# Three attention layers, one core: the order of issues, of engine work and of three PSUM banks

**Profiler page.** One profiled execution on the slowest core, in us unless ns is written; L12 is line 12 of the kernel. 1 busy time (PEld: TensorE's weight loads), 2 busy tenths in 40 slices (PEclk: granted clock), 3 DMA queues, 4 the chain that ended last, 5 costly groups with the idle time before them and its releaser, 6 DMA issues. The chain is left out here.

```text
span 3029.7 us, 66563 instructions
## 1 busy us (share of the span) xinstructions
PE 2752.4 (91%) x20128; PEld 2457.8 (81%) x20128; DVE 2437.9 (80%) x7209; ACT 2362.9 (78%) x6600; POOL 1805.6 (60%) x1550
## 2 busy tenths in 40 slices
PE   8999999999988899899898898898989998989886
PEld 7888888888877788788787788888888887888875
DVE  6999999999877778778787777787777787877775
ACT  7999999999976677777776677677777776777764
POOL 3777766666655656655555556656555555555554
PEclk9999999999999999999999999999999999999997
DMA  2111111111157766766776766767767667677674
GB/s 89 35 35 36 35 35 36 35 35 35 42 176 232 209 211 217 218 209 213 218 220 210 234 209 216 212 215 216 219 204 217 216 210 218 211 219 221 208 216 164
DMA packets 383585, 500.40 MB, mean 165 GB/s; under 512 B 58112, under 2 KB 345728, under 8 KB 382848
## 3 DMA queue, kind: packets, MB, share of 16 engines
q1 hardware_dynamic: 383232, 496.16, 53.3%
HBM read 219.24 MB, written 201.33 MB: 139 GB/s over the span
## 5 line engine op out<-in xcount | busy, mean ns | idle before, releaser
L557 POOL TENSOR_TENSOR probs<-probs,recs 128x1024 f32<-128x1024 f32 x288 | 545.8, 1895 | 794.4 <-DVE recs L1048 794.4
L764 ACT ACTIVATE split<-pj,bc 128x256 fp32r<-128x256 f32 x576 | 241.5, 471 | 522.3 <-issue 398.2
L779 ACT ACTIVATE probs<-logits,nmax 128x256 f32<-128x256 f32 x1152 | 575.5, 504 | 65.3 <-DVE turned_sb L1056 59.0
L1056 DVE STREAM_TRANSPOSE turned_sb<-probs 128x512 f32<-128x512 f32 x576 | 605.0, 1090 | 9.3 <-DMA turned<-turned_sb 6.1
L1026 DVE SCALAR_TENSOR_TENSOR split<-pj,bc,split 128x256 fp32r<-128x256 f32 x576 | 248.3, 473 | 321.4 <-ACT split L764 318.8
L772 ACT ACTIVATE stack<-split 64x768 fp32r<-64x768 f32 x576 | 485.8, 843 | 3.4
L76 PE MATMUL pj<-xt_hi,w_lo 128*128 128x256 f32 x1728 | 483.3, 280 | 3.1 <-DVE xt_lo L1020 3.1
L78 PE MATMUL pj<-xt_hi,w_hi 128*128 128x256 f32 x1728 | 482.4, 279 | 0.0
L77 PE MATMUL pj<-xt_lo,w_hi 128*128 128x256 f32 x1728 | 482.3, 279 | 0.0
L1035 DVE CUSTOM_DVE_ANT_0 logits<-s,mask 128x256 f32<-128x256 f32 x1152 | 438.6, 419 | 1.4
L1452 PE MATMUL pt<-pt_copy,v 128*64 128x256 f32 x1536 | 220.3, 409 | 195.9 <-issue 193.8
(11 more groups left out here) (118 smaller groups left out, 7590.1 us busy)
## 6 DMA issues: line engine op xcount, KB each, us to landing
turned<-turned_sb SPq DMA_DIRECT2D x288, 512.0 KB, 5.2
pt_copy<-turned SPq DMA_DIRECT2D x288, 512.0 KB, 4.5
stack<-split SPq DMA_DIRECT2D x576, 128.0 KB, 4.4
y<-out SPq DMA_DIRECT2D x128, 384.0 KB, 4.9
x<-y SPq DMA_DIRECT2D x96, 384.0 KB, 4.7
x<-x SPq DMA_DIRECT2D x32, 384.0 KB, 3.1
adj<-adj SPq DMA_DIRECT2D x128, 64.0 KB, 4.5
w_whole<-att_w SPq DMA_DIRECT2D x3, 2304.0 KB, 10.9
```

The costliest lines, as they stand in the source:

```text
L557: pool.tensor_tensor(probs[:, heads, :, :].rearrange("p h t n -> p (h t) n"), probs[:, heads, :, :].rearrange("p h t n -> p (h t) n"), rec ...
L779: last = act.activation(probs[:, (HEADS * u + h) % 4, t, :], logits[:, h % 2, t, :], ACT.Exp, scale=-1.0, bias=nmax[:, u, h, t:t + 1], acc ...
L1056: last = dve.transpose(turned_sb[b][:, :, :].rearrange("p k (z h q) -> p k z h q", z=NT, h=2 * NT)[:, :, kt], probs[:, 2 * b:2 * b + 2, :, ...
```

**Timings so far.**

| what | value |
|---|---|
| time, median of 3 | 3040.04 us (3033.63 to 3040.24) |
| the profiled execution | 3031.44 us, span 3029.7 us |
| PE busy | 2752.4 us (91%) |
| DVE busy | 2437.9 us (80%) |
| ACT busy | 2362.9 us (78%) |
| POOL busy | 1805.6 us (60%) |
| scratch write (turned<-turned_sb), 288 of them | 5.2 us from issue to landing |
| read back (pt_copy<-turned), 288 of them | 4.5 us from issue to landing |
| stack<-split, 576 of them | 4.4 us from issue to landing |

**Reference program.**

```python
def layer(x, Wq, bq, Wk, bk, Wv, bv, Wf, bf, adj):      # x: (32, 256, 384)
    q, k, v = (_heads(x @ W + b) for W, b in ((Wq, bq), (Wk, bk), (Wv, bv)))   # (32, 6, 256, 64)
    scores = jnp.einsum('bhqd,bhkd->bhqk', q, k) / np.sqrt(64)
    probs = jax.nn.softmax(scores + jnp.where(adj, 0.0, NEG)[:, None], axis=-1)
    ctx = jnp.einsum('bhqk,bhkd->bhqd', probs, v)
    return ctx.transpose(0, 2, 1, 3).reshape(32, 256, 384) @ Wf + bf
```

**Patch.** The issuing engine's slot goes from `move(cur,2)`, `fetch(prev,0)`, `lay(prev,1)`, `fetch(prev,1)`, store, `lay(prev,2)`, `fetch(prev,2)`, `move(new,0)`, load, `lay(cur,0)`, `move(new,1)` to `fetch(prev,0)`, `lay(prev,2)`, `move(cur,2)`, `fetch(prev,1)`, store, `lay(cur,0)`, `fetch(prev,2)`, `move(new,0)`, load, `lay(cur,1)`, `move(new,1)`. The write of the second pair of heads moves into the slot before. VectorE's, ScalarE's, GpSimd's and TensorE's slots are put in another order: VectorE turns pair 0 after the fourth head's maximum, makes the low part of the third chunk of Q and K one slot later, and takes the statistics per tile of tokens. In the banks, `back0` and `x1` change places, and TensorE's waits follow that. No operation on data is added or taken away. The same moves in the crossing from the first layer are cut from the diff here.

```diff
@@ -257,7 +257,7 @@
         X, QK = (0, 1), (2, 3, 4)
         HI_STEPS = len(X) + len(QK)
         CROSSING_BANKS = (dict(x0=0, x1=1, qk0=1, v0=0, qk1=1, v1=0, qk2=1), dict(x0=0, x1=1, qk0=0, qk1=1, qk2=0))
-        BANK_ORDER = ("v0", "x0", "v1", "x1", "back0", "back1", "qk0", "qk1", "qk2")
+        BANK_ORDER = ("v0", "x0", "v1", "back0", "x1", "back1", "qk0", "qk1", "qk2")
 
         def split_of(half, u, k):
 
@@ -380,24 +380,26 @@
                 sp.dma_start(pt_sb[:, c, :, :], turned_dram[c].rearrange("b p n -> p b n")).then_inc(fetched[c], 16)
 
             def slot(new, cur, prev, old, stored):
+                if prev:
+                    fetch(*prev, 0)
+                    lay(*prev, 2)
                 if cur:
                     move(*cur, 2)
                 if prev:
-                    fetch(*prev, 0)
-                    lay(*prev, 1)
                     fetch(*prev, 1)
                 if stored:
                     store(*stored)
                 elif prev == first:
                     g_store(*g_odd)
-                if prev:
-                    lay(*prev, 2)
+                if cur:
+                    lay(*cur, 0)
+                if prev:
                     fetch(*prev, 2)
                 if new:
                     move(*new, 0)
                 if cur:
                     load_again(*cur)
-                    lay(*cur, 0)
+                    lay(*cur, 1)
                 if new:
                     move(*new, 1)
                 if new and new[1] and new[0] % HALVES == 2 and layer_of(new[0]) + 1 < LAYERS:
...
@@ -572,14 +575,13 @@
                     normalise(*prev, 2)
                 if cur:
                     normalise(*cur, 0)
+                if new:
+                    make_mask(*new, prev)
+                if cur:
+                    add_output_bias(*cur, layer_of(cur[0]))
+                    normalise(*cur, 1)
                 if old:
                     inverse_std(*old, EPS)
-                if cur:
-                    add_output_bias(*cur, layer_of(cur[0]))
-                    normalise(*cur, 1)
-                if new:
-                    make_mask(*new, prev)
-                if old:
                     layer_norm(*old)
                 if new:
                     part = 2 * (new[0] % HALVES) + new[1] - 8
@@ -787,7 +789,6 @@
 
             def slot(new, cur, prev, old):
                 if old:
-                    high_ct(*old, 1, layer_of(old[0]))
                     high_ct(*old, 2, layer_of(old[0]))
                 if cur:
                     own_rows(*cur, 1)
@@ -801,23 +802,23 @@
                 if new:
                     high_xt(*new, 1)
                 if cur:
+                    exp(*cur, 2)
                     own_rows(*cur, 2)
-                    exp(*cur, 2)
+                    exp(*cur, 3)
                 if new:
                     high_qk(*new, 0, layer_of(new[0]))
-                if cur:
-                    exp(*cur, 3)
-                if new:
+                    high_qk(*new, 1, layer_of(new[0]))
                     own_rows(*new, 0)
-                    high_qk(*new, 1, layer_of(new[0]))
                 if cur:
                     exp(*cur, 4)
+                if prev:
+                    high_ct(*prev, 0, layer_of(prev[0]))
+                if cur:
+                    exp(*cur, 5)
+                if prev:
+                    high_ct(*prev, 1, layer_of(prev[0]))
                 if new:
                     high_qk(*new, 2, layer_of(new[0]))
-                if prev:
-                    high_ct(*prev, 0, layer_of(prev[0]))
-                if cur:
-                    exp(*cur, 5)
 
             def crossing():
                 g_relu(*g_odd, 0)
@@ -1066,56 +1067,57 @@
                 dve.wait_ge(back_made, at(NT, half, u, t + 1))
                 dve.tensor_tensor(mix[:, t, :], bank(half, u, f"back{t}")[:, 0:D], residual[u][:, t, :], ALU.add).then_inc(back_read, 1)
 
-            def statistics(half, u):
-                for t in range(NT):
-                    dve.wait_ge(back_read, at(NT, half, u, t + 1))
-                    dve.bn_stats(stats[:, t, :], mix[:, t, :]).then_inc(bn, 1)
-                for t in range(NT):
-                    held(dve, bn, at(NT, half, u, t + 1), passed)
-                    dve.bn_aggr(mv[:, t, :], stats[:, t, :]).then_inc(aggr, 1)
+            def statistics(half, u, t):
+                dve.wait_ge(back_read, at(NT, half, u, t + 1))
+                dve.bn_stats(stats[:, t, :], mix[:, t, :]).then_inc(bn, 1)
+                held(dve, bn, at(NT, half, u, t + 1), passed)
+                dve.bn_aggr(mv[:, t, :], stats[:, t, :]).then_inc(aggr, 1)
 
             def slot(new, cur, prev, old):
-                if old:
-                    low_ct(*old, 1, layer_of(old[0]))
                 if cur:
                     mask_and_max(*cur, 0)
+                    low_qk(*cur, 2, layer_of(cur[0]))
                 if old:
                     low_ct(*old, 2, layer_of(old[0]))
+                if prev:
+                    turn(*prev, 2)
+                if cur:
+                    mask_and_max(*cur, 1)
                 if new:
                     low_xt(*new, 0)
-                if cur:
-                    mask_and_max(*cur, 1)
-                if prev:
-                    turn(*prev, 2)
-                if new:
-                    low_xt(*new, 1)
                 if cur:
                     mask_and_max(*cur, 2)
                     invert(*cur, 0)
                 if old:
                     add_back(*old, 0)
-                if cur:
-                    mask_and_max(*cur, 3)
+                if new:
+                    low_xt(*new, 1)
                 if old:
                     add_back(*old, 1)
-                    statistics(*old)
+                if cur:
+                    mask_and_max(*cur, 3)
+                    turn(*cur, 0)
+                    invert(*cur, 1)
+                if old:
+                    statistics(*old, 0)
                 if new:
                     low_qk(*new, 0, layer_of(new[0]))
                 if cur:
-                    invert(*cur, 1)
                     mask_and_max(*cur, 4)
-                    turn(*cur, 0)
+                if old:
+                    statistics(*old, 1)
+                if cur:
+                    mask_and_max(*cur, 5)
                 if new:
                     low_qk(*new, 1, layer_of(new[0]))
                 if cur:
-                    mask_and_max(*cur, 5)
                     turn(*cur, 1)
-                if new:
-                    low_qk(*new, 2, layer_of(new[0]))
                 if prev:
                     low_ct(*prev, 0, layer_of(prev[0]))
                 if cur:
                     invert(*cur, 2)
+                if prev:
+                    low_ct(*prev, 1, layer_of(prev[0]))
 
             def crossing():
                 g_maximum(*g_odd, 0)
...
@@ -1367,10 +1368,10 @@
                 if (half, u) == second:
                     pe.wait_ge(v_read, at(NT, *first, NT))
                     pe.wait_ge(pj_read, split_of(*first, QK[2]))
-                elif t == 0:
+                elif half and t == 0:
                     pe.wait_ge(pj_read, split_of(half, u, QK[1]) - HI_STEPS)
                 elif half:
-                    pe.wait_ge(v_read, at(NT, half, u, 1 - NT))
+                    pe.wait_ge(pj_read, split_of(half, u, X[0]))
                 if t == 0:
                     pe.wait_ge(x_loaded[u], half * 32 + 32)
                 for c in range(DC):
@@ -1381,14 +1382,16 @@
                 if chunk == 0:
                     pe.wait_ge(w_split, weights_split(layer))
                     pe.wait_ge(pj_read, split_of(half, u, X[1]))
+                    if half:
+                        pe.wait_ge(v_read, at(NT, half, u, 1 - NT))
+                        pe.wait_ge(back_read, at(NT, half, u, 1 - 3 * NT))
                 elif (half, u) == first:
                     pe.wait_ge(pj_read, split_of(half, u, QK[chunk - 1]))
                 elif (half, u) == second:
                     pe.wait_ge(pj_read, split_of(half, u, (X[1], QK[0])[chunk - 1]))
-                else:
-                    pe.wait_ge(back_read, at(NT, half, u, chunk - 3 * NT))
-                    if chunk == 2:
-                        pe.wait_ge(v_read, at(NT, half, u, 0))
+                elif chunk == 2:
+                    pe.wait_ge(v_read, at(NT, half, u, 0))
+                    pe.wait_ge(back_read, at(NT, half, u, 2 - 3 * NT))
                 hi, lo = w_hi[layer % 2], w_lo[layer % 2]
                 cols = slice(chunk * P, (chunk + 1) * P)
                 for m in (Q, K):
@@ -1412,12 +1415,11 @@
                                    first=c == 0, last=c == DC - 1)
                 last.then_inc(v_made, 1)
 
-            def make_back(half, u, t, new, cur, layer):
+            def make_back(half, u, t, cur, layer):
                 if t == 0:
                     pe.wait_ge(ct_split, at(DC, half, u, DC))
```

(51 more changed lines are left out.)

**Effect.** The edit saved 8.5% of the run time.

The changed kernel takes 2779.87 us (median of 4 runs, 2774.75 to 2786.77) against 3040.14 us before: a ratio of 0.915, 95% interval 0.9122 to 0.9177. That is 260 us, or 2.8 us for each of 94 slots. The forecast had 2900 us and a lower bound of 2800.

The account below looks back on a forecast made before the run. It took TensorE, held up by the probabilities' round trip in the attention layers, as the bound: 1.2 us of wait plus 0.3 us of clock, 1.5 us over 94 slots, 141 us off, giving 2900 us, range 2800 to 3030 us.

Parts of the forecast that it names:

- TensorE's wait for the contexts: Attention layers: the probabilities' round trip holds TensorE up, 28.1 us of wait in 300 us, 2.2 us a slot.
- Faster, by more than 0.3%: Whole kernel: the outcome faster by over 0.3%, given a chance of 0.82.
- the third pair's way from its turn to its read: Attention slot: third pair written 2.6 us sooner, read issued about 1612.1 instead of 1614.4, contexts' data about 2.3 us earlier.
- of 2.2 us of wait 1.2 us come off: Each attention slot: about 1.2 us of TensorE's 2.2 us wait ahead of the contexts should go.
- the discount: Attention slots: only 1.2 of 2.2 us counted, as DMA at 0.71 has less room and VectorE nears its limit.
- the clock gives back 0.3 us: TensorE in attention layers: mean granted clock 0.95 costs 1.2 us a slot, of which some 0.3 us return.
- the two readings: TensorE in attention layers, per slot: 2.2 us of wait ahead of the contexts and 1.2 us of lost clock.
- the new bank order's waits on evictions: TensorE's extra waits on evictions: priced at nothing, as a copy is done while TensorE makes the next product.
- The way to slower: In-order queue: late first pair's turn holds third pair's read and next moves, 1.5 us more a slot, about 3180 us.

**Why the prediction missed.**

The main cause: before, a slot of the attention layers (the program's step from one sample to the next) was a closed loop through the one in-order queue of transfers, 22.6 us around. The probabilities of each of three pairs of heads are turned by VectorE, written to a scratch in DRAM, and read back for the contexts. In the loop came the writes of the second and the third pair, each waited for until it had landed (5.2 and 5.6 us), then the transfer of the first chunk of Q and K, whose landing ScalarE waited for, the two evictions of the third chunk, and its transfer, which stood at the head of the next slot with that slot's reads and writes behind it. The queue spent 947.9 us of 2170 us waiting for the scratch writes; in the changed kernel 1.8 us. Moving the second pair's write one slot earlier, and nothing else, took the kernel to 2781.6 us, against 2779.9 us for the whole change, although its queue still waited 461.6 us for landings of the third pair's write: what counts is whether a landing lies in a loop that is as long as the slot. Moving only the third chunk's transfer behind the second pair's write, with the writes in their old order, took the kernel to 2900.2 us. With the loop gone, TensorE is busy for 1842.1 of 1920 us of the attention layers (1948.5 of 2170 before).

**That TensorE's wait for the contexts is where the time is** was right as a reading: 28.1 us of 300 before, 2.7 us after. But the wait was a symptom: the loop set the slot, and this is where TensorE's spare time collected. Faster, by more than 0.3%, was right too.

**That the third pair's way from its turn to its read becomes 2.3 us shorter, and that this is the gain,** is the step that failed. The write did go out 2.5 us sooner, 0.1 us after the turn instead of 2.6 us. The whole way shortened by only 0.4 us (8.2 to 7.8 us), since the read stands behind the next sample's first write, and that was issued 7.3 us after the third pair's turn (1620.98 less 1613.64), not 5.5 us after it, as a slot of the old kernel suggested. The gain was 2.8 us a slot. The chain had been followed from the turn to the contexts only; followed on, through the transfers behind that read, to the same issue of the next slot, it would have come round to itself. With all of the change but its queue order, the kernel took 3142.4 us, slower than before, so the gain is the queue's.

**That of 2.2 us of wait 1.2 us come off** was too little: idle time of TensorE fell by 143.6 us, 1.5 us a slot. The reason for the discount, that transfers would have less room in a shorter slot, went the other way for two of three kinds: scratch writes land in 2.9 us instead of 5.2, Q and K transfers in 3.2 instead of 4.4, and only reads take longer, 4.9 instead of 4.5.

**That the clock gives back 0.3 us** was the largest miss of size: TensorE's busy time in the attention layers fell by 106.4 us, 1.1 us a slot. Up to 85 us of it, 0.9 us a slot, is the clock (194.5 us at the lower level, half speed, before, and 23.9 us after; an estimate that takes TensorE as busy all that time); where the rest comes from is open. But it is no separate gain. With 12 useless matmuls put into each slot's wait of the old kernel the granted clock was 0.99 instead of 0.96, TensorE's own work took some 55 us less, and the time was 3039.5 us, unchanged. While the queue's loop sets the slot, a slow TensorE fills waiting time; the clock becomes worth something only once TensorE is the one that all wait for. In full, the two readings were 3.4 us a slot, or about 2720 us; the prediction took 1.5 us of them, or 2900 us, and allowed down to 2800. With 2.8 us a slot the change took four fifths, so the discounts put 2779.9 us outside the range.

**That the new bank order's waits on evictions are free** holds for the total. In the changed kernel TensorE waits 14.0 us ahead of the input transposes for VectorE's low part of x, a wait that the old bank order did not have, and 24.8 us for the low part of the contexts, which comes with VectorE's new order and not with the banks. The old kernel with only its queue reordered, the third pair's read ahead of the next sample's first write, has neither of these waits and takes 2782.8 us, the same; it waits 54.8 us for Q and K transfers instead. So the price does not show in the time, and no run put the new bank order in by itself.

**The way to slower,** a late turn of the first pair that holds back all behind it, was named with 3180 us. It did not come in the change, but it is real: with the new queue order alone the kernel took 3249.7 us, and its queue waited 1379.0 us of 2380 for VectorE's turns. What the changes on VectorE and its neighbours bring is that this price is not paid; with the third pair's read ahead of that write there is nothing to pay, and they are not needed (2782.8 us).

On the clock, the Trainium skill's page TensorE: Matmul & The Clock Gate, section "HAM oscillation", tells how waits for DMA between bursts of matmuls drop the clock to half. The trace agrees on the clock: 0.71 between 1600 and 1603.5 us in the kernel before, behind a wait of 1.8 us for the third contexts' data and one of 0.5 us for a Q and K transfer, and 0.92 over the attention layers with the new queue order alone, where the wait for the contexts was largest (316.9 us). The page also counts the slow stretches as time added to the kernel. By that rule, filling the wait should have brought time back; here, where the queue's loop set the slot, it brought none (ratio 1.0005), and the measurement decides.

**What to carry to other kernels.**

Where one queue issues everything in order, read the queue's own waits before those of the busiest engine, and follow one issue until the same issue comes again: if landings, evictions and issues add up to the slot, that loop is the bound, however busy the other engines look. An issue that waits for the landing of a transfer issued just ahead of it is worth moving, so that other issues come in between; here one write, moved a slot earlier, was the whole gain, but a read put behind a write that depends on it cost 6.9%. When the queue bounds the slot, filling an engine's wait with harmless work tells cheaply whether that engine's speed matters at all: here it gave a higher clock and the same time.

**What the runs showed of the hardware.**

- Scratch writes of 512 KB landed in a median of 5.2 us in the kernel before and in 2.9 us in the changed one, at a higher mean rate (238 against 211 GB/s in the attention layers). With only the second pair's write moved they took 4.3 us, with the two other orders of the queue, tried in the old kernel, 3.3 and 3.4 us. What makes them land sooner was not tried; they are issued at other moments, beside other transfers.
- The granted clock of TensorE in the attention layers went from 0.96 to 0.99 when 12 matmuls of 128x256 (1.63 us in one slot) were put into each slot's wait, with no change of time.
- A transfer's issue that waits for a landing follows it at once: the reads of the second and the third pair were issued 0.1 us behind the landings of their writes in the kernel before, over 87 slots.
